# The residual blend moved from the third message-passing layer into the second

## What was changed

The blend of 5x leaves the third layer. In the second layer, once a group of m1 + m2 has been stored for the gathers, VectorE overwrites that group of node_sums with 5x + m1; m1 is loaded back from memory beside x. The third layer then adds the plain products of the gathered m1 + m2, which makes 5x + m1 + m2 + m3 in node_sums, so its subtraction and its blend fall away, and the mean is taken from node_sums itself. 46 of the 49 blends stand in the second layer's loop, three in the first three chunks of the third. SyncE issues the loads of x and m1 in the second layer ahead of the stores of the same group; the load of x used to be in the third. The last step of a group's normalisation (`finish`) moves from the even chunk, right behind `spread_of`, to the next odd chunk, right ahead of the next `centre`.

```diff
@@ VectorE, products
-                            if k == 2:
-                                v.tensor_tensor(out=late[c % LATE][:, :, :], in0=late[c % LATE][:, :, :], in1=early(c),
-                                                op=ALU.subtract).then_inc(diff_ready, 1)
-                                dve.wait_ge(diff_ready, c + 1)
@@ VectorE, groups
+                        LAST_BLENDS = NG - (NCH - 6) // 2
...
-                        gchain = Chain(dve, gch, 2)
+                        gchain = Chain(dve, gch, 1)
+
+                        def blend(g):
+
+                            h = g % 2
+                            dve.wait_ge(x_read[h], 16 * (2 * (g // 2) + 2) + 16 * (g == NG - 1))
+                            dve.wait_ge(stored[g % STORES], 16 * (stores_of(g % STORES) + g // STORES + 1))
+                            v.scalar_tensor_tensor(out=group_of(g), in0=x_in[h][:, :, :], scalar=5.0, in1=x1_in[h][:, :, :],
+                                                   op0=ALU.mult, op1=ALU.add).then_inc(blended, 1)
 
                         def centre(g):
 
                             h = g % 2
                             gchain.body(g)
-                            dve.wait_ge(x_read[h], 16 * (g // 2 + 1) + 16 * (g == NG - 1))
                             hold(dve, added, added_by(2, chunks_before(g)))
-                            gchain.step(v.scalar_tensor_tensor(out=blend[h][:, :, :], in0=x_in[h][:, :, :], scalar=5.0,
-                                                               in1=group_of(g), op0=ALU.mult, op1=ALU.add))
-                            gchain.step(v.tensor_reduce(avg[:, :], blend[h][:, :, :], AX, ALU.add))
+                            gchain.step(v.tensor_reduce(avg[:, :], group_of(g), AX, ALU.add))
                             hold(dve, y_ready, g)
                             v.scalar_tensor_tensor(out=z[:, :, :], in0=wide(avg[:, :]), scalar=-1.0 / D,
-                                                   in1=blend[h][:, :, :], op0=ALU.mult, op1=ALU.add).then_inc(z_ready, 1)
+                                                   in1=group_of(g), op0=ALU.mult, op1=ALU.add).then_inc(z_ready, 1)
@@ VectorE, the loop over chunks
+                            if k == 1 and c >= 7 and c % 2:
+                                blend((c - 7) // 2)
+                            if k == 2 and c < LAST_BLENDS:
+                                blend(NG - LAST_BLENDS + c)
                             if k == 2 and c >= 5:
                                 if c % 2:
+                                    if c >= 7:
+                                        finish((c - 7) // 2)
                                     centre((c - 5) // 2)
-                                else:
+                                elif c >= 6:
                                     spread_of((c - 6) // 2)
-                                    finish((c - 6) // 2)
@@ SyncE
+                        def load_x(g):
+                            hold(sp, blended, g - 1)
+                            sp.dma_start(x1_in[g % 2][:, :, :].rearrange("p b d -> p (b d)"), by_run(means[0], g)
+                                         ).then_inc(x_read[g % 2], 16)
+                            if g == NG - 1:
...
+                            else:
+                                sp.dma_start(x_in[g % 2][:, :, :], by_block(x, g, N)).then_inc(x_read[g % 2], 16)
+
                         for k in range(2):
                             for g in range(NG):
...
+                                if k == 1 and g == 0:
+                                    for q in range(STORES):
+                                        sp.wait_ge(stored[q], 16 * stores_of(q))
+                                if k == 1 and g < NG - 1:
+                                    load_x(g)
                                 sp.wait_ge(added, added_by(k, chunks_before(g)))
+                                hold(sp, stored[g % STORES], 16 * (k * stores_of(g % STORES) + g // STORES))
                                 sp.dma_start(by_run(means[k], g), group_of(g).rearrange("p b d -> p (b d)")
                                              ).then_inc(stored[g % STORES], 16)
...
-                        load_x(0)
-                        load_x(1)
+                        load_x(NG - 1)
```

More of the change, by code:

```diff
@@ L303, in front @@
                 late = [tmp(f"late{q}", [P, CW, D]) for q in range(LATE)]
-                x_in, blend, y_out = pair("x_in", [P, GB, D]), pair("blend", [P, GB, D]), pair("y_out", [P, GB, D])
+                x_in, x1_in, y_out = pair("x_in", [P, GB, D]), pair("x1_in", [P, GB, D]), pair("y_out", [P, GB, D])
                 z, sq = tmp("z", [P, GB, D]), tmp("sq", [P, GB, D])
@@ L329, in front @@
                 x_read, y_stored = [fsem(f"x_read{h}") for h in range(2)], [fsem(f"y_stored{h}") for h in range(2)]
-                (lanes_ready, spread_ready, summed, added, diff_ready, zeroed, z_ready, sq_ready, var_ready, rs_ready,
+                (lanes_ready, spread_ready, summed, added, blended, zeroed, z_ready, sq_ready, var_ready, rs_ready,
                  inverted, y_ready, emptied_sums, cleared, gch) = (fsem(n) for n in (
-                     "lanes_ready", "spread_ready", "summed", "added", "diff_ready", "zeroed", "z_ready", "sq_ready",
+                     "lanes_ready", "spread_ready", "summed", "added", "blended", "zeroed", "z_ready", "sq_ready",
                      "var_ready", "rs_ready", "inverted", "y_ready", "emptied_sums", "cleared", "group_chain"))
@@ L722, in adds @@
                                     "p (m d) -> p m d", m=w), op=ALU.add).then_inc(added, 1)
+                        LAST_BLENDS = NG - (NCH - 6) // 2
+                        assert all(last_group_of(c) < NG - LAST_BLENDS + c for c in range(LAST_BLENDS))
                         def wide(t):
                             return t.unsqueeze(2).broadcast_to([P, GB, D])
-                        gchain = Chain(dve, gch, 2)
+                        gchain = Chain(dve, gch, 1)
[5 more added lines that the diff above has]
+                                                   op0=ALU.mult, op1=ALU.add).then_inc(blended, 1)
                         def centre(g):
@@ L898, in _ @@
                         sp.wait_ge(ids_out, 64)
+                        def load_x(g):
[3 more added lines that the diff above has]
+                            if g == NG - 1:
+                                for d, s in last_group(x, x_in[g % 2], False):
+                                    sp.dma_start(d, s).then_inc(x_read[g % 2], 16)
+                            else:
+                                sp.dma_start(x_in[g % 2][:, :, :], by_block(x, g, N)).then_inc(x_read[g % 2], 16)
                         for k in range(2):
@@ L925, in _ @@
                             sp.dma_start(y_lanes[:, g * GB:(g + 1) * GB, :], y_out[h][:, :, :]).then_inc(y_stored[h], 16)
-                            if g + 2 < NG:
-                                load_x(g + 2)
                         sp.dma_start(y_lanes[:, NBLK:, :], zeros[:, 0:WB * D].rearrange("p (b d) -> p b d", d=D)
```

## The computation

```python
scale = 1.0 / (num_layers + 1)               # num_layers = 3
final = x0 * scale
for _ in range(num_layers):
    summed = segment_sum(x[src], dst, N)
    x = summed / maximum(count, 1)           # x becomes m1, m2, m3
    final = final + x * scale
y = layernorm(x0 + final)                    # the same as layernorm(5*x0 + m1 + m2 + m3), eps scaled
# then: edge network on y[src], y[dst], edge_attr; node network; layernorm(y + ...)
```

## The kernel as it stood

| what | value |
|---|---|
| time, median of 3 runs | 2664.83 us (2662.29 to 2668.99) |
| the profiled execution's own time, its span | 2660.32 us, 2657.7 us |
| busy share of the span: VectorE, GpSimd, TensorE, ScalarE | 79%, 67%, 66%, 46% |
| first layer, about 390 to 640 us of the span | VectorE busy 156.73 of the first 230 us |
| second layer, about 640 to 919 us | VectorE 34.47, GpSimd 46.27 of 60 us (760 to 820) |
| third layer, about 919 to 1303 us | VectorE 312.99, GpSimd 171.47 of 360 us (940 to 1300) |
| from issue to landing, load of one group of x | 3.3 / 4.2 / 4.6 us (min / median / max) |

### Its profile

One profiled execution on the slowest core, in us unless ns is written; L12 is line 12 of the kernel. 1 busy time (PEld: TensorE's weight loads), 2 busy tenths in 40 slices (PEclk: granted clock), 3 DMA queues, 4 the chain that ended last, 5 costly groups with the idle time before them and its releaser, 6 DMA issues. The chain is left out here.

```text
span 2657.7 us, 61378 instructions
## 1 busy us (share of the span) xinstructions
PE 1749.1 (66%) x18555; PEld 1200.7 (45%) x18555; DVE 2108.9 (79%) x6029; ACT 1233.8 (46%) x2949; POOL 1775.6 (67%) x1491
## 2 busy tenths in 40 slices
PE   0323346763666555555388878878888888748886
PEld 0222235652344323333155655655555555536664
DVE  3988987763555588888799988889889888838887
ACT  0069229983444344444444434444444344326664
POOL 5977727776777664444158888888888888863332
PEclk9999997765666655555588898898888788969998
DMA  1034304443333444544455556555555555537785
GB/s 44 2 77 110 84 10 139 128 128 91 108 111 113 114 95 104 115 104 112 109 107 94 102 93 98 90 96 96 91 99 92 94 97 91 93 73 188 195 195 128
DMA packets 543405, 273.18 MB, mean 103 GB/s; under 512 B 350944, under 2 KB 467528, under 8 KB 543280
## 3 DMA queue, kind: packets, MB, share of 16 engines
q1 hardware_dynamic: 344428, 223.20, 31.2%
q0 software_dynamic: 87808, 22.57, 12.0%
q10 hardware_dynamic: 111044, 26.04, 5.0%
HBM read 168.13 MB, written 103.48 MB: 102 GB/s over the span
## 5 line engine op out<-in xcount | busy, mean ns | idle before, releaser
L844 PE MATMUL bank<-spread,lanes 128*128 128x128 f32 (+1 forms) x1568 | 533.5, 501 | 384.1 <-ACT lanes L980 243.0
L1644 POOL DMA_INDIRECT backward<-h_sums,h_put_src x392 | 634.2, 1618 | 138.9 <-issue 87.2
L844 PEld LDWEIGHTS bank<-spread,lanes 128*128 128x128 f32 x1568 | 356.7, 287 | 560.3 <-ACT lanes L980 385.0
L408 POOL DMA_INDIRECT ring<-in_x_dram,src_get x392 | 446.0, 1138 | 188.2 <-issue 160.9
L721 DVE TENSOR_TENSOR node_sums<-node_sums,bank 128x128 f32 (+1 forms) x784 | 277.0, 353 | 113.9 <-PE bank L844 23.7
L425 POOL DMA_INDIRECT late<-means,get_c x196 | 187.4, 956 | 175.1 <-DVE spread L703 127.2
L1634 POOL DMA_INDIRECT h_y_src<-y_rows,get_c x196 | 209.9, 1071 | 108.2 <-issue 108.2
L980 ACT ACTIVATE lanes<-off,one 128x256 f32<-128x256 f32 (+1 forms) x294 | 170.2, 579 | 205.4 <-PE bank L844 199.4
L425 POOL DMA_INDIRECT ring<-means,get_c x196 | 195.5, 997 | 72.1 <-issue 59.4
L1906 PE MATMUL bank<-h_unpack,h_s_part 128*32 128x512 bf16 x588 | 198.3, 490 | 0.0
L1913 PE MATMUL bank<-h_feat_t,w1e 128*128 128x512 f32 x196 | 122.1, 708 | 64.0 <-ACT h_feat_t L1984 63.6
(11 more groups left out here) (293 smaller groups left out, 5202.1 us busy)
## 6 DMA issues: line engine op xcount, KB each, us to landing
means<-node_sums SPq DMA_DIRECT2D x98, 256.0 KB, 2.1
backward<-zeros SPq DMA_DIRECT2D x98, 256.0 KB
h_y_win<-y_lanes SPq DMA_DIRECT2D x392, 64.0 KB
h_rows<-src_padded SPq DMA_DIRECT2D x98, 256.0 KB
node_sums<-lane_dram SPq DMA_DIRECT2D x49, 256.0 KB
y_rows<-y_out SPq DMA_DIRECT2D x49, 256.0 KB, 2.2
y_lanes<-y_out SPq DMA_DIRECT2D x49, 256.0 KB, 3.0
h_at<-place_dram SPq DMA_DIRECT2D x98, 128.0 KB
```

The source lines that it names most:

```text
L408: pool.indirect_dma_start(ring[n % RING][:, u, :], None, x, bass.IndirectOffsetOnAxis(get[SRC][:, n, u:u + 1].bitcast(U32), 0)).then_inc(g ...
L844: ins = nc.tensor.matmul(bank[h][:, u * w:(u + 1) * w], lanes[h][:, u, :], spread[h][:, u * w:(u + 1) * w], start=True, stop=True)
L1644: pool.indirect_dma_start(backward[u // 2], bass.IndirectOffsetOnAxis(ix_put[m % 2][:, u:u + 1].bitcast(U32), 0), sums[m % 2][:, u, 0:D], ...
```

## A guess before measuring

The prediction took VectorE to bound the third layer and GpSimd's gathers the second. 46 x 1.55 = 71 us saved, less 10 us for gathers and loads and 4 us at the border, gave 57 us: 2608 us, between 2590 and 2640.

## On the chip

New time over old: 0.9924, so faster.

The changed kernel takes 2645.84 us (median of 5 runs, 2639.19 to 2649.01) against 2665.64 us of the kernel before in the same runs: a ratio of 0.9924, 95% interval 0.9908 to 0.9940. That is faster by 20 us, above the range that was predicted (2590 to 2640 us) and a third of the 57 us forecast.

A forecast was written before the change was run, and what follows sets the result against it.

The forecast's parts named there:

- the 57 us forecast: Whole kernel: 71 us saved in the third layer less 14 us of costs; faster by over 0.3% had chance 0.93.
- 6.3 us were forecast: Third layer: a group falls from 7.83 to about 6.3 us, still above the 5.2 us that GpSimd needs.
- What the third layer gives up: Third layer, per group: blend 0.684, two subtractions 0.436, root wait 0.39, semaphore waits some 0.05 us; 1.55 us in all.
- all of it lies on VectorE's path: Third layer: the whole 1.55 us a group shortens VectorE's path, 46 x 1.55 = 71 us.
- the 71 us forecast: Third layer: gain from 46 groups that each lose 1.55 us on VectorE.
- the late place of the last step saves 0.39 us a group: Third layer: the last step, a chunk later, no longer waits for ScalarE's root, 17.8/46 = 0.39 us a group.
- the 2608 us forecast: Whole kernel: predicted time after a gain of 57 us, range 2590 to 2640 us.
- 46 blends hide under GpSimd's gathers: Second layer: blends add 0.34 us per chunk, giving VectorE about 1.84 us of work in GpSimd's 2.6 us.
- the loads raise the DMA engines' share to 4.6 of 5.2 us a group: Second layer: x adds about 1.7 us and the first mean perhaps 0.8 us to 2.1 us of transfers.
- slower gathers and the border would cost 14 us: Second layer: 10 us for slower gathers and late loads, 4 us at the border of the layers.
- What was feared most: Second layer: transfers saturate, a group takes 7 instead of 5.2 us, 88 us lost, 2682 us; slower by over 0.3%: 0.04.

## Afterwards

### Why the prediction was wrong

**The main cause.** The third layer came out at 7.26 us a group where 6.3 us were forecast, because its limit changed from VectorE to a loop of waits through VectorE, ScalarE and TensorE: the centred group goes to ScalarE for squaring, ScalarE then makes the next chunk's one-hots, TensorE multiplies by them, VectorE adds the product and only then finishes the old group and centres the next. With nothing altered but ScalarE's order (one-hots ahead of the square, root one chunk later) the kernel took 2593.18 us instead of 2645.84 us, and a group 6.09 us.

**What the third layer gives up.** It was said that a group loses the blend (0.684 us), two subtractions (0.436 us), the wait for the root (0.39 us) and some 0.05 us of semaphore waits, 1.55 us in all. All of that did vanish from VectorE's rows, and VectorE could run a group in 6.09 us against 7.83 us before, 1.74 us less, as the reordered kernel shows. The sum was not too large.

**That all of it lies on VectorE's path: this step failed.** VectorE was 87% busy, and a chain that was hidden by only 0.9 us was not looked for: in the kernel before, the product was ready at 1109.88 us and its add started at 1110.77. From the end of z, VectorE was through with all that stands ahead of that add after 4.73 us before and 2.69 us after. The change took 2.0 us out of this stretch (two subtractions, the wait for the root, the last step and the small waits between them), and the chain, 4.07 us from z to add, came out. VectorE now waits 52.3 us for TensorE in 320 us. Of the 71 us forecast, 30.6 came.

**That the late place of the last step saves 0.39 us a group: this had the wrong sign.** The step went from a place where it ran under the chain to a place behind the add, inside the loop, where its 0.89 us lengthen every turn. With it put back, the changed kernel took 2611.67 us and 6.37 us a group, although VectorE again waited 17.5 us for the root; moved alone in the kernel before, it made that slower, 2675.58 against 2665.23 us. A wait that costs VectorE 0.37 us was worth having, since in that time the chain ran on. The reordered kernel keeps the late place, does not wait for the root and is 0.28 us a group faster than the one with the step put back, so the late place may pay once the loop is open; the new order with the step put back was not run.

That 2611.67 us lies close to the 2608 us forecast is in part luck. That kernel still waits for the root, which was to go, and its group fell by 1.46 us all the same, of which blend and subtractions are 1.12 us: the small waits between instructions gave about 0.3 us and not 0.05.

**The second layer.** It was said that 46 blends hide under GpSimd's gathers, that the loads raise the DMA engines' share to 4.6 of 5.2 us a group, and that slower gathers and the border would cost 14 us. The share became 0.90 and the layer with its border lost 9.9 us (7.2 and 2.7): about right. With nearly all loads left out and the blends kept (on old rows, so that the right x and m1 are left out), the share went back to 0.38, the gathers to 256.5 us and the border to 10.7 us. So the loads cost it, not the blends; as the gathers took 254.0 to 257.0 us in three profiles without these loads or with nearly none and 258.9 to 262.8 us in three with them, the size stays rough; the kernel's time fell by 5 us, within the scatter of the runs. What was feared most, that VectorE waits for its loads in every group, did not happen: the profile lists no such wait.

The Trainium skill, "DMA: Bandwidth & Descriptors", Specifications, says that transfers under 512 bytes miss line rate. The trace agrees: between 640 and 905 us, with the loads of x in rows of 128 bytes and of the first mean in long runs added, the queue that carries SyncE's transfers moved 47.03 MB in 73.1% of the DMA engines' time, against 25.30 MB in 25.9% before, 1.9 times the bytes in 2.8 times the time. A load of x took 4.3 us from issue to landing and one of the first mean, as large, 3.0 us; but x is issued right behind the mean on the same queue, so that part of its time may be spent behind it.

The Trainium skill, "Perfetto Trace Analysis", Optimization Strategy, advises to find the gaps on the contended engine and what blocks it, and says that a gap that repeats can mean too few buffers. The first half is what showed the cause here. The second does not fit here: a gap of 1.2 us on average repeated in every group (52.3 us in 44 groups), and with the same buffers and another order on ScalarE 3.3 us of it were left in 260 us.

### What to carry to other kernels

Before time is taken out of the busiest engine, look at the other engines' latest arrivals: how long before its use does each operand land? If the slack is smaller than the cut, the gain ends there. In a software pipeline the order on the helping engine counts as the order on the busy one does (here 53 us for ScalarE's order, 34 us for the place of VectorE's last step): work that waits for this turn's result should stand behind work that the next turn needs and that waits for nothing. And work moved to get rid of a wait must not land between the end of one turn's chain and the start of the next.

### What the runs showed of the hardware

In the second layer after the change, at a DMA share of 0.90 to 0.93 and 206 to 211 GB/s, GpSimd's gathers suffered little while their descriptors were written: half of them took 945 ns or less, against 944 ns before, and the mean went from 998 to 1034 ns by more long ones. Over the layer that is 202.6 against 195.5 us busy, 7.1 us, as much as the layer grew from its first to its last gather (7.2 us), with the idle time between them unchanged. VectorE's wait for gathered rows in that layer even fell, from 78.3 to 58.7 us, as its blends filled that time.

TensorE's granted clock was 0.50 in the third layer before and 0.54 after, mostly the lower of its two levels (1.2 GHz), while it idled a part of every chunk. Its 2.08 us for a chunk are half of the 4.07 us from z to the add, so an engine that is idle almost half of the time stood on the path that sets the end. More speed there does shorten the loop: in three groups of the changed kernel part of these matmuls ran at the higher level, and where they took 1.85, 1.74 and 1.60 us instead of 2.08, the group took 7.04, 6.92 and 6.78 us instead of 7.26, the same time less to 0.01 us. No run shows a whole layer at the higher level.
